# Second attention in halves, score copies on ScalarE, low parts and logits moved, other dummies

### What does this kernel compute?

```python
x = x + _L0_attn_ref(_layernorm(x), Wq, Wk, Wkg1, Wkg2, bkg2, Wv, Wg, bg, Wo)   # gated linear attention
x = x + _L0_ffn_ref(_layernorm(x), gate_w, wg, wu, wd)                           # 16 experts, top 2

# attention: 8 heads, one chunk of 128 tokens, so the carried state is zero
q, k = x @ Wq, x @ Wk * scaling
gk = log_sigmoid(x @ Wkg1 @ Wkg2 + bkg2) / 16
v, g = x @ Wv, x @ Wg + bg
gkc = cumsum(gk)
A = tril((q * exp(gkc)) @ (k * exp(-gkc)).T)
o = A @ v
o = (o - mean(o)) / sqrt(var(o) + 1e-5)          # per head
return (silu(g) * o) @ Wo

# experts: scores = softmax(x @ gate_w.T), top 2 renormalised into combine[T, 16]
a = silu(x @ wg[e]) * (x @ wu[e]) * combine[:, e]
y = sum over e of a @ wd[e]
```

### Which lines change?

- Normalising and gating write their result in two halves of 256 columns, each with a signal of its own (`half_ready`); the transposes of a half go to a bank of their own, and VectorE and ScalarE copy one half each.
- On TensorE the decay's product comes after the first half of the queries, the cumulative sum after the first quarter of the value projection, and the whole gate projection after the scores.
- ScalarE copies the four score banks and squares the heads' outputs; the product with the values writes two banks; gating no longer goes through a copy. A square root on a constant is added behind the SiLU.
- `up_low(0)` moves from ahead of the decay chain to behind the values, `up_low(1)` from ahead of the heads' norm to beside the output product.
- The output product is made in two halves of columns, and the residual sum and the layer statistics follow in halves.
- The high part of the normalised x is written straight from the transposed banks. The first expert's up product begins before the logits and has its terms in another order; the logits write another bank.
- Dummies: 18 become 14, 10 become 11, and 3 are new behind the last transposes.

The new semaphores' declarations are left out.

```diff
@@ -649,50 +655,52 @@
             mm.then_inc(pe_done, 1)
 
 
-            def turn_x(src, b):
+            def turn_x(src, banks, n):
+
                 for c in range(CC):
-                    tr = nc.tensor.transpose(bank[b][:, c * T:(c + 1) * T], src[:, c * P:(c + 1) * P], ident[:, :])
+                    if c % 2 == 0:
+                        pe.wait_ge(half_ready, 2 * n + c // 2 + 1)
+                    tr = nc.tensor.transpose(bank[banks[c // 2]][:, c % 2 * T:(c % 2 + 1) * T], src[:, c * P:(c + 1) * P],
+                                             ident[:, :])
                 tr.then_inc(pe_done, 1)
 
             stay_warm(16, "v")
-            pe.wait_ge(dve_done, 3)
-            turn_x(t1, "t0")
-            pe.wait_ge(dve_done, 4)
+            turn_x(t1, ("t0", "t1"), 0)
             pe.wait_ge(gla_landed, 16 * 5)
             pe.wait_ge(tail_landed, 16 * TAIL_LOADS)
+            pe.wait_ge(x_kept, 1)
             for c in range(CC):
+                if c == CC // 2:
+                    pe.wait_ge(x_kept_act, 1)
                 mm = nc.tensor.matmul(bank["s0"][0:16, 0:T], w_kg1[:, c, :], xT[:, c, :], start=(c == 0), stop=(c == CC - 1))
             mm.then_inc(pe_done, 1)
 
-            def project_gla(w, b):
-
-                for m in range(GKT):
+            def project_gla(w, b, ms):
+                for m in ms:
                     for c in range(CC):
                         mm = nc.tensor.matmul(bank[b][:, m * T:(m + 1) * T], w[:, c, m * P:(m + 1) * P], xT[:, c, :],
                                               start=(c == 0), stop=(c == CC - 1))
                 return mm
 
-            project_gla(w_gq, "k")
+            def project_wide(w, b, cs):
+                for c in cs:
+                    mm = nc.tensor.matmul(bank[b][:, :], xT[:, c, :], w[:, c, :], start=(c == 0), stop=(c == CC - 1))
+                return mm
+
+            project_gla(w_gq, "k", range(1))
             pe.wait_ge(act_done, 2)
             nc.tensor.matmul(bank["s1"][:, 0:C // 2], t2[0:16, 0:T], w_kg2[:, :], start=True, stop=True)\
               .then_inc(pe_done, 1)
-            project_gla(w_gk, "v").then_inc(pe_done, 1)
-            for c in range(CC):
-                mm = nc.tensor.matmul(bank["o"][:, :], xT[:, c, :], w_gv[:, c, :], start=(c == 0), stop=(c == CC - 1))
-            mm.then_inc(pe_done, 1)
-            pe.wait_ge(dve_done, 5)
+            project_gla(w_gq, "k", range(1, GKT))
+            project_gla(w_gk, "v", range(GKT)).then_inc(pe_done, 1)
+            project_wide(w_gv, "o", range(1))
+            pe.wait_ge(dve_done, 3)
             for m in range(GKT):
                 mm = nc.tensor.matmul(bank["t1"][:, m * T:(m + 1) * T], t0[:, m * P:(m + 1) * P], upper_sb[:, :],
                                       start=True, stop=True)
             mm.then_inc(pe_done, 1)
-
-            def project_gate(chunks):
-                for c in chunks:
-                    mm = nc.tensor.matmul(bank["a"][:, :], xT[:, c, :], w_gg[:, c, :], start=(c == 0), stop=(c == CC - 1))
-                return mm
-
-            project_gate(range(2))
-            pe.wait_ge(dve_done, 6)
+            project_wide(w_gv, "o", range(1, CC)).then_inc(pe_done, 1)
+            pe.wait_ge(dve_done, 4)
             for h in range(GH):
                 r = (h * GK) % P
                 m = h * GK // P
@@ -700,40 +708,52 @@
                 mm = nc.tensor.matmul(bank[at][:, m * T:(m + 1) * T], t2[r:r + GK, C // 2 + m * T:C // 2 + (m + 1) * T],
                                       t2[r:r + GK, m * T:(m + 1) * T], start=True, stop=True)
             mm.then_inc(pe_done, 1)
-            project_gate(range(2, CC)).then_inc(pe_done, 1)
+            project_wide(w_gg, "a", range(CC)).then_inc(pe_done, 1)
             pe.wait_ge(pool_done, 1)
-            pe.wait_ge(dve_done, 7)
+            pe.wait_ge(dve_done, 5)
             for h in range(GH):
-                mm = nc.tensor.matmul(bank["k"][:, h * GV:(h + 1) * GV], at_sb[:, h, :], v_gla[:, h * GV:(h + 1) * GV],
-                                      start=True, stop=True)
+                to = bank["k" if h < GH // 2 else "o"]
+                mm = nc.tensor.matmul(to[:, h % (GH // 2) * GV:(h % (GH // 2) + 1) * GV], at_sb[:, h, :],
+                                      v_gla[:, h * GV:(h + 1) * GV], start=True, stop=True)
             mm.then_inc(pe_done, 1)
-            stay_warm(18, "v")
-            pe.wait_ge(dve_done, 8)
-            turn_x(t0, "v")
-            pe.wait_ge(dve_done, 9)
-            for c in range(CC):
-                mm = nc.tensor.matmul(bank["o"][:, :], xT[:, c, :], w_go[:, c, :], start=(c == 0), stop=(c == CC - 1))
-            mm.then_inc(pe_done, 1)
-
-
-            stay_warm(10, "v")
-            pe.wait_ge(dve_done, 10)
-            turn_x(t1, "t0")
-            pe.wait_ge(dve_done, 11)
-            for c in range(CC):
-                mm = nc.tensor.matmul(bank["t1"][:, 0:E], xT[:, c, :], gate_sb[:, c, :], start=(c == 0), stop=(c == CC - 1))
-            mm.then_inc(pe_done, 1)
-            pe.wait_ge(dve_done, 12)
+            stay_warm(14, "v")
+            turn_x(t0, ("v", "t0"), 1)
+            pe.wait_ge(x_kept, 2)
+            for half in range(2):
+                cols = slice(C // 2 * half, C // 2 * (half + 1))
+                for c in range(CC):
+                    if half == 0 and c == CC // 2:
+                        pe.wait_ge(x_kept_act, 2)
+                    mm = nc.tensor.matmul(bank["oa"[half]][:, cols], xT[:, c, :], w_go[:, c, cols],
+                                          start=(c == 0), stop=(c == CC - 1))
+                mm.then_inc(pe_done, 1)
+
+            stay_warm(11, "v")
+            turn_x(t1, ("t0", "t1"), 2)
+            stay_warm(3, "v")
+
+            def logits():
+                pe.wait_ge(x_kept, 4)
+                for c in range(CC):
+                    mm = nc.tensor.matmul(bank["o"][:, 0:E], xT[:, c, :], gate_sb[:, c, :],
+                                          start=(c == 0), stop=(c == CC - 1))
+                mm.then_inc(logits_made, 1)
 
             def up(e):
 
+                if e == 0:
+                    pe.wait_ge(x_hi_ready, 2)
                 pe.wait_ge(up_lo_ready, e + 1)
                 if e >= 2:
                     pe.wait_ge(act_ready, e - 1)
                 hi = up_hi[e % 3][:, :, :].rearrange("p n (c i) -> p n c i", c=CC)
                 lo = experts_lo[e % EXPERT_SLOTS][:, 0:2, :].rearrange("p n (c i) -> p n c i", c=CC)
-                for c in range(CC):
-                    for n, (a, b) in enumerate(((x_hiT, hi), (x_loT, hi), (x_hiT, lo))):
+                for n, (a, b) in enumerate(((x_hiT, hi), (x_hiT, lo), (x_loT, hi))):
+                    if e == 0 and n == 1:
+                        logits()
+                    if e == 0 and n == 2:
+                        pe.wait_ge(dve_done, 6)
+                    for c in range(CC):
                         mm = nc.tensor.matmul(ps_s[e % 2][:, :], a[:, c, :], b[:, :, c, :],
                                               start=(c == 0 and n == 0), stop=(c == CC - 1 and n == 2))
                 mm.then_inc(up_done, 1)
@@ -892,28 +912,50 @@
 
             act.wait_ge(var_ready, 1)
             nc.scalar.activation(col[:, 3:4], col[:, 2:3], ACT.Sqrt).then_inc(std_ready, 1)
+            def keep_x(b):
+
+                nc.scalar.activation(xT[:, CC // 2:CC, :].rearrange("p c t -> p (c t)"), bank[b][:, 0:C // 2], ACT.Copy)\
+                  .then_inc(x_kept_act, 1)
+
+            act.wait_ge(pe_done, 4)
+            keep_x("t1")
             act.wait_ge(applied, BLOCKS * G)
-            up_high(0)
             act.wait_ge(pe_done, 5)
             nc.scalar.activation(t2[0:16, 0:T], bank["s0"][0:16, 0:T], ACT.Copy).then_inc(act_done, 1)
             act.wait_ge(abs_ready, 1)
             nc.scalar.activation(t3[:, 0:C // 2], t3[:, 0:C // 2], ACT.Exp, scale=-1.0).then_inc(exp_neg, 1)
             act.wait_ge(exp_neg, 1)
             nc.scalar.activation(t3[:, 0:C // 2], t3[:, 0:C // 2], ACT.Ln, bias=one_c).then_inc(ln_ready, 1)
-            act.wait_ge(pe_done, 9)
+            act.wait_ge(pe_done, 8)
             nc.scalar.activation(t1[:, 0:C // 2], bank["t1"][:, 0:C // 2], ACT.Exp).then_inc(decay_ready, 1)
             nc.scalar.activation(t1[:, C // 2:C], bank["t1"][:, 0:C // 2], ACT.Exp, scale=-1.0).then_inc(decay_ready, 1)
+            up_high(0)
+            act.wait_ge(pe_done, 10)
+            for r, at in enumerate(("s0", "s1", "t0", "t1")):
+                nc.scalar.activation(at_sb[:, :, :].rearrange("p (m r) t -> p m r t", r=4)[:, :, r, :],
+                                     bank[at][:, 0:GKT * T].rearrange("p (m t) -> p m t", m=GKT), ACT.Copy)\
+                  .then_inc(scores_kept, 1)
             up_high(1)
             act.wait_ge(gate_ready, 1)
             nc.scalar.activation(t3[:, :], t3[:, :], ACT.Silu).then_inc(silu_ready, 1)
+            nc.scalar.activation(col[:, 51:52], one_c, ACT.Sqrt)
```

(93 more changed lines are left out.)

### What does the profiler show before the change?

The page is one execution under the profiler, slowest core; times in us unless marked ns, Lnnn a source line. Parts: engine busy times, 40 slices in busy tenths (PEclk is TensorE's granted clock), DMA queues, the critical chain, the costliest instruction groups (busy, mean ns, idle before and its releaser), DMA issues. The chain is left out here.

```text
span 940.6 us, 27594 instructions
## 1 busy us (share of the span) xinstructions
PE 910.7 (97%) x10826; PEld 645.5 (69%) x10833; DVE 675.3 (72%) x1665; ACT 588.9 (63%) x1556; POOL 367.4 (39%) x1021
## 2 busy tenths in 40 slices
PE   4999999999999999999999999999999999788998
PEld 4767677777777777777777777777776665445886
DVE  6577586667666766676667666766679988856885
ACT  5366675666666666666666666666667766443874
POOL 3234442443244324432443244324434333201796
PEclk9999999999999999999999999999999999998999
DMA  8211211111111111111111111111111101692691
GB/s 228 97 46 47 35 47 46 55 27 47 47 55 27 47 46 55 28 47 46 55 27 46 46 54 29 46 47 55 27 47 46 23 5 45 225 350 78 221 354 41
DMA packets 85650, 69.18 MB, mean 74 GB/s; under 512 B 55424, under 2 KB 75792, under 8 KB 82064
## 3 DMA queue, kind: packets, MB, share of 16 engines
q1 hardware_dynamic: 85136, 67.41, 24.1%
q10 hardware_dynamic: 384, 0.00, 0.0%
HBM read 67.14 MB, written 0.26 MB: 72 GB/s over the span
## 5 line engine op out<-in xcount | busy, mean ns | idle before, releaser
L810 ACT ACTIVATE prob<-prob,neg_max 128x384 f32<-128x384 f32 (+2 forms) x576 | 329.7, 576 | 42.1 <-DVE neg_max L1078 41.8
L1058 DVE CUSTOM_DVE_ANT_0 prob<-bank_s,mask_sb,neg_max 128x384 f32<-128x384 f32 (+2 forms) x288 | 155.8, 579 | 174.6 <-PE bank_t L507 162.7
L1070 DVE STREAM_TRANSPOSE probT<-prob 128x1536 f32<-128x1536 f32 (+3 forms) x145 | 234.4, 1616 | 0.7 <-ACT prob L810 0.7
L981 POOL COPY nm_raw<-nm_raw 64x4 f32<-64x4 f32 x144 | 26.3, 183 | 341.2 <-issue 306.3
L1058 DVE CUSTOM_DVE_ANT_0 prob<-bank_t,mask_sb,neg_max 128x384 f32<-128x384 f32 (+2 forms) x288 | 155.2, 577 | 0.0
L942 POOL TENSOR_TENSOR c_lo<-raw,c_hi 128x512 fp32r<-128x512 f32 (+1 forms) x96 | 123.2, 1294 | 75.9 <-ACT c_hi L776 75.9
L986 POOL COPY nm_raw<-nm_raw 32x8 f32<-32x8 f32 x576 | 105.4, 183 | 33.5
L507 PE MATMUL bank_t<-k_ring,q_sb 32*32 32x384 f32 (+1 forms) x2048 | 111.8, 480 | 0.0
L507 PE MATMUL bank_s<-k_ring,q_sb 32*32 32x384 f32 (+1 forms) x2048 | 109.8, 480 | 1.3 <-DVE nm_raw L1058 1.3
L810 ACT ACTIVATION_READ_ACCUMULATOR prob<-prob,neg_max 128x1 f32 x576 | 109.2, 190 | 0.0
L536 PEld LDWEIGHTS bank_o<-probT,v_ring 128*32 128x32 f32 x3200 | 84.1, 110 | 21.8 <-issue 19.9
(11 more groups left out here) (240 smaller groups left out, 1566.8 us busy)
## 6 DMA issues: line engine op xcount, KB each, us to landing
raw<-in_ctx_rest SPq DMA_DIRECT2D x24, 1024.0 KB, 4.9
expert<-in_wg SPq DMA_DIRECT2D x16, 512.0 KB, 5.9
expert<-in_wu SPq DMA_DIRECT2D x16, 512.0 KB, 6.9
expert<-in_wd SPq DMA_DIRECT2D x16, 512.0 KB, 9.1
mask_sb<-in_mask SPq DMA_DIRECT2D x112, 48.0 KB, 2.3
wk_nat<-in_wkT SPq DMA_DIRECT2D x4, 256.0 KB, 6.4
wv_nat<-in_wvT SPq DMA_DIRECT2D x1, 1024.0 KB, 8.4
wq_nat<-in_wq SPq DMA_DIRECT2D x4, 256.0 KB, 7.9
```

The costliest lines, as they stand in the source:

```text
L810: nc.scalar.activation(held, held, ACT.Exp, bias=neg_max[s % 2][:, n:n + 1], scale=-1.0, accum_out=row_sum[s % 2][:, n:n + 1]).then_inc(pr ...
L981: nc.gpsimd.tensor_copy(held[0:2 * Q, 1, heads], held[2 * Q:P, 0, heads]).then_inc(quarter_moved, 1)
L1058: nc.vector.tensor_tensor_reduce(out=prob[u % PROB_SLOTS][:, r, 0:w], in0=ps_head[r][:, 0:w], in1=mask_sb[:, t, 0:w], scale=-1.0, scalar=n ...
L1070: nc.vector.transpose(probT[:, pair_slot(p), a:b, 0:tiles_of(s), Q * (u % 2):Q * (u % 2 + 1)], prob[u % PROB_SLOTS][:, a:b, 0:cols_of(s)] ...
```

### How fast was the old version?

| | before |
|---|---|
| median of 3 runs | 940.95 us (940.71 to 942.32) |
| the profiled execution's own time | 942.3 us |
| its span | 940.6 us |
| TensorE busy | 910.7 us, 97% |
| VectorE busy | 675.3 us, 72% |
| ScalarE busy | 588.9 us, 63% |
| GpSimd busy | 367.4 us, 39% |
| granted TensorE clock, mean | 0.995 |

### What happened to the run time?

The edit hardly moved the run time (-0.27%).

The changed kernel takes 939.26 us (median of 19 runs, 937.86 to 941.16); the kernel before, in 19 runs beside it, 941.71 us (940.29 to 943.71). The ratio is 0.9973, with a 95% interval of 0.9965 to 0.998: 2.5 us faster. The two profiled executions lie further apart, 942.3 and 939.18 us, with spans of 940.6 and 937.5 us. The mean granted clock was 0.995 in the one of before and 0.998 in the other.

A forecast was written before the change was run, and what follows sets the result against it. A serial chain ahead of 16 experts that keep TensorE almost never idle was taken to bound the kernel: 940.95 less 5.8 us (attention 2.8, clock 3.0) plus 1.8 given back is 936.95; predicted 936.9 us, within 934.9 to 939.2.

The forecast's parts named there:

- Attention: From attention's normalising to the experts: split copies 0.9 us, overlapped halves 0.8, a removed TensorE wait 1.27, less 0.2; about 2.8 us.
- The split copies: The xT copy, 0.70 us whole, should take about 0.4 split over VectorE and ScalarE; three such places give 0.9 us.
- The wait for the triangle: TensorE's 1.27 us wait before the product with the values goes, with scores made earlier and copied by ScalarE.
- Clock: Before the experts: more dummies and an earlier up product keep the clock from 0.50, saving 3.0 us in the up matmuls.
- The part given back: At the first expert's transposes TensorE will now wait for the gated activation, losing about 1.8 us of the 5.8 gained.
- moves with attention by only some 2.2 to 2.8 us: Router, low part of expert 2 and gating come only that much earlier, so TensorE will wait for them.
- only change place on TensorE, so they give nothing: The logits, 1.38 us on TensorE, are merely moved behind the first up matmuls and were counted as no gain.
- An end that moves with the start: Over 16 experts with TensorE almost never idle, an earlier start moves weight loads and the kernel's end alike.
- The baseline: The kernel before was put at 940.95 us, and the traced 3.0 us clock loss was subtracted from that time.
- The way to the other side: Fewer dummies before the output product drop the clock, costing 4 to 5 us; end 941.5 us or above; slower: chance 0.04.

### Why was the prediction right, and where its size was off?

The forecast was 936.9 us, 4.05 us less than the 940.95 known then, within 934.9 to 939.2, and faster by over 0.2% as the likeliest outcome. By the ratio the gain is 0.27% (0.20 to 0.35), about 2.5 us: the direction was right, the size 1.5 us too large. The measured 939.26 us itself lies just above the range; the kernel before was slower too in those runs, 941.71 us for 940.95, and the ratio applied to 940.95 gives 938.4.

**The main cause.** The gain has two parts, a clock that no longer falls ahead of the experts and a shorter attention. From the normalising of attention to the end the traces give 111.17 us before and 108.09 after. With the dummies alone, in the kernel before, that time was 109.54 us, 1.63 less; the new order gave 1.45 us on top. The other way round, the new order without the dummies gave 0.99 us and the dummies then 2.09. The timings weigh the two differently. The dummies alone came to a ratio of 0.999 (interval 0.9976 to 1.0005), which cannot be told from nothing; the new order alone came to 0.9976 (0.9966 to 0.9986), and both together to 0.9973 (0.9965 to 0.998). So the medians show the new order as a gain by itself, and what the dummies add to a median is not resolved.

**Attention: 2.8 us forecast, 2.27 measured.** The split copies took 0.42 us, as thought. The wait for the triangle was to vanish; 0.58 of its 1.27 us stayed. `up_low(0)` now runs on VectorE (842.63 to 844.91) beside the triangle on GpSimd, which took 2.80 us for 1.09. Had it taken 1.09 us again it would have been done at 844.15 (843.06 and 1.09), ahead of the end of the gate projection at 845.34. The triangle took 2.80 us in all six traces with the new order and 1.09 in both with the old. That this overlap is what stretched it was not tested alone. The times fit an engine that stands still while the other works: the triangle ended 0.95 us behind VectorE's low part.

**Clock: 3.0 us forecast, 3.29 measured.** The logits and two up products took 9.95 us before (862.05 to 872.00) and 6.66 after (859.88 to 866.54), at a granted clock of 1.00 for 0.50, that is 2.4 GHz for 1.2. With the dummies alone, in the old order, they took 7.1 us (861.58 to 868.70), so 2.8 of the 3.29 us are the clock's; the rest came with the order. Without the dummies the changed kernel's clock fell to 0.50 again and normalising to first transposes took 13.08 us instead of 10.60. The page "TensorE: Matmul & The Clock Gate" of the Trainium skill, section "What's actually happening", lists two states, 1.2 and 2.4 GHz, by how busy TensorE has been; by that rule, the trace agrees.

**The part given back: 1.8 us forecast, 1.78 measured, and that is luck.** TensorE waited from 866.54 to 868.32 us for the first gated activation. The forecast had that activation ready 2.1 us ahead of its use in the kernel before and said that its chain "moves with attention by only some 2.2 to 2.8 us" where TensorE moves by 5.8; from these numbers the wait comes to 0.9 to 1.5 us (5.8 - 2.1 - 2.8 and 5.8 - 2.1 - 2.2), not to 1.8. The chain moved by 1.60, from 869.86 to 868.26, and that made up for it. It moved less than attention's 2.27 because the step by which the logits "only change place on TensorE, so they give nothing" failed. Behind four up matmuls the logits were copied 4.19 us after the start of the normalising, 3.46 before. With the dummies alone, in the old order, the stretch from there to the first transposes was 9.89 us, 0.71 shorter than the changed kernel's 10.60. Putting the logits first did nothing by itself (10.63), since the router's exponential then waited for ScalarE; with `down_high(0)` moved out of its way too, the stretch was 9.66 us.

**An end that moves with the start: failed by about 0.4 us.** As far as the first transposes the sum was right to within 0.5 us (4.0 forecast, 3.52 measured, from 871.84 to 868.32). From there to the end the changed kernel took 69.18 us and the kernel before 68.76. The chain of work that ended last went another way, by the pages of the kernel before, of the changed kernel, and of the changed kernel with zeros in place of GpSimd's low parts for eight experts:

```profile
PE 7%; DVE 3%; POOL 1%; DMA 1%; issue 1%; ACT 0%; POOLq 0%; SPq 0%; DVEq 0%; ACTq 0%
```

```profile
POOL 6%; PE 4%; DVE 2%; issue 1%; ACT 0%; POOLq 0%; DVEq 0%; ACTq 0%
```

```profile
PE 9%; DVE 2%; issue 1%; POOL 1%; ACT 0%; POOLq 0%; DVEq 0%; ACTq 0%
```

In the changed kernel GpSimd's low parts follow each other without slack: GpSimd's and VectorE's slow each other, to 4.2 and 3.77 us, and from the middle of the stretch the experts come every 4.41 us. With the zeros they came every 4.33 us, and the whole stretch was 0.56 us shorter. In the kernel before GpSimd's low part grew to 4.25 us by the ninth expert, with VectorE's at 3.77; the experts came every 4.35 us there, and then one came after 4.84, behind which VectorE's took only 2.9 to 3.2. The difference goes with the clock: in the two traces where it fell ahead of the experts the time from the first transposes to the end was 68.76 and 68.78 us, and in the five where it held and GpSimd did its full work 69.08 to 69.18. How a slower start leaves GpSimd its slack was not tested. The forecast had looked at TensorE's share and at the loads alone.

**The baseline.** The forecast took the loss of clock from one trace and gave it to the median. That trace had a mean clock of 0.995 and took 942.3 us. In the runs beside the experiments the kernel before had 0.993 to 0.998, and those at 0.998 took 939.07 to 941.97 us; there is less to win in them. How much of a run's loss lies ahead of the experts its mean clock alone does not tell: the changed kernel's trace had 0.998 with a clock of 1.00 from 852 to 870 us, and most of its loss stood at 760 to 780 (0.93). The traced pair differs by 3.08 us from normalising to end, the medians by 2.45. That step made the forecast gain about 0.6 us too large.

**The way to the other side** was a fall of the clock ahead of the output product, with 14 dummies for 18. It did not come: from 852 to 870 us the changed kernel's granted clock was 1.00.

### What carries over to other kernels?

Before crediting a regained clock to a median, look at the mean granted clock of many runs, and at where in the trace it is lost: a trace shows one draw. When a wait on one engine is shortened, follow the next chain op by op and ask what now stands in front of it; here four matmuls stood ahead of the logits, and with these gone one conversion on ScalarE and a table load held the router. Elementwise work of VectorE and GpSimd on SBUF is not free to overlap, so a low part put "beside" something on the other engine has to be priced at its slowed duration, on both sides.

### What did the runs show of the hardware?

- A tiny VectorE instruction can wait for a large GpSimd one: a TENSOR_SCALAR of 128x16 took 0.23 us in the kernel before, 0.31 or 0.57 with GpSimd's low part near it, and 1.34 us when that part had been slowed and was still running; it ended 0.04 us after it. Not every one waits: a copy of 128x16 from a bank took 0.17 us during the same low part.
- GpSimd's triangle of 128x1024 took 1.09 us where VectorE's low part overlapped only its second half, and 2.80 us where VectorE's started ahead of it. GpSimd's low part of 128x1024 took 2.38 us alone and 4.2 to 4.3 us beside VectorE's, VectorE's of 128x2048 2.28 alone and 3.6 to 3.8.
- Of the two engines, the one that started first kept its time and the other lost about the time of the overlap: 1.71 of 1.85 us, 0.43 of 0.57, 1.34 of 1.47 and 1.84 of 1.96 in the four cases that follow. VectorE's low part, started 0.43 us ahead of the triangle, took its 2.28 us, and the triangle ended 0.95 us behind it. In the kernel before the triangle was 0.52 us ahead: it kept 1.09 us, and VectorE's low part took 2.71. With `down_high(0)` made earlier GpSimd's low part was 0.88 us ahead and took 2.35 us, VectorE's 3.62. With expert 2's low part made early VectorE's was 0.33 us ahead and took 2.29 us, and GpSimd's ended 2.26 us behind it, after 4.22.
- The clock fell in the kernel before without a long gap: TensorE was busy 0.84, 0.39, 0.27 and 0.94 us of the four microseconds from 859 to 863, with the fall at the end of them.
- A ScalarE table load took 1.28 us, and the activation behind one began 0.01 us after it (a load from 846.75, its activation at 848.04 in the changed kernel). The page "ScalarE: Activation LUTs" of the Trainium skill, section "What ACT_TABLE_LOAD costs", has 1.28 us for the load and 1.38 us for a drain, 2.66 in all; the load agrees, and of the drain nothing is seen here: the activation ahead of this load ended at 846.73, so the measured 1.3 us decides.
